# Batched one-hot tiles, bias products between transposes, three bridge steps and loads ahead of stores in a graph layer

### What does this kernel compute?

```python
# x: (50000, 256) f32; src, dst, edge_type_8: (12500,) int32, edges sorted by dst; W: (8, 256, 256); W_root: (256, 256)
h = jnp.maximum(_layernorm(x, axis=-1), 0.0)
...
seg = dst * r + edge_type
sums = jax.ops.segment_sum(h[src], seg, num_segments=n * r)
cnt = jax.ops.segment_sum(jnp.ones_like(src, dtype=x.dtype), seg, num_segments=n * r)
mean = (sums / jnp.maximum(cnt, 1.0)[:, None]).reshape(n, r, fin)
out = jnp.einsum('nri,rio->no', mean, W) + h @ W_root + bias
return x + jax.nn.relu(out)
```

### What was edited?

Four edits stand in one diff. The one-hot tiles of the sort are made for five blocks by one comparison and two multiplications with broadcast operands, instead of two fused instructions a block; one of the two pairs of a SORT step becomes a split job. The bias product of a job is cut into one product per row tile, issued between the transposes of the next job instead of ahead of the job's own products. BRIDGE has three steps instead of one, and ROOT two fewer. SyncE issues the load of a step ahead of its store.

```diff
--- before.py
+++ after.py
 EPS = 1e-05
 SORT_BLOCKS = 10
+BATCH = SORT_BLOCKS // 2
...
-SPLIT = {MSG: (2, 5), BRIDGE: (0, 1), AGG: (0, 1, 2, 3, 4, 5), ROOT: (0, 1)}
+SPLIT = {SORT: (1,), MSG: (2, 5), BRIDGE: (0, 1), AGG: (0, 1, 2, 3, 4, 5), ROOT: (0, 1)}
...
-        lengths = [self.BLOCKS // SORT_BLOCKS, 4, self.TILES // EDGE, 1, self.BLOCKS // EDGE]
+        lengths = [self.BLOCKS // SORT_BLOCKS, 4, self.TILES // EDGE, 3, self.BLOCKS // EDGE]
...
+                if st.turn is not None or st.base + UNROLL < STEPS:
+
+                    sp.dma_start(flat(xin[u]), node_rows(x, st.after(UNROLL))).then_inc(x_in[u], 16)
                 sp.dma_start(node_rows(out, st), flat(xout[u % 2])).then_inc(x_out[u], 16)
-                if st.turn is not None or st.base + UNROLL < STEPS:
-
-                    sp.dma_start(flat(xin[u]), node_rows(x, st.after(UNROLL))).then_inc(x_in[u], 16)
...
-            def one_hot_tiles(b):
-
-                wait(dve, s_perm, b - SORT_RING + 1)
-                for c, val in enumerate((cols_, colk)):
-                    ins = V.tensor_scalar(tiles2[:, b % SORT_RING, c, :], iota_f[:, 0:TEVEN], colq[:, b:b + 1],
-                                          val[:, b:b + 1], ALU.is_equal, ALU.mult)
-                ins.then_inc(s_tile, 1)
+            def batch(c):
+
+                ring = c * BATCH % SORT_RING
+                return tiles2[:, ring:ring + BATCH, 0, :], tiles2[:, ring:ring + BATCH, 1, :]
+
+            def over_tiles(cols, c):
+
+                return cols[:, c * BATCH:(c + 1) * BATCH].rearrange("p (b a) -> p b a", a=1).broadcast_to([P, BATCH, TEVEN])
+
+            def one_hot_tiles(c):
+
+                wait(dve, s_perm, (c + 1) * BATCH - SORT_RING)
+                q = iota_f[:, 0:TEVEN].rearrange("p (b q) -> p b q", b=1).broadcast_to([P, BATCH, TEVEN])
+                V.tensor_tensor(batch(c)[1], q, over_tiles(colq, c), ALU.is_equal).then_inc(s_hot, 1)
+
+            def carry_values(c):
+
+                into_src, into_key = batch(c)
+                dve.wait_ge(s_hot, c + 1)
+                V.tensor_tensor(into_src, into_key, over_tiles(cols_, c), ALU.mult)
+                V.tensor_tensor(into_key, into_key, over_tiles(colk, c), ALU.mult).then_inc(s_tile, 1)
...
-                    sort = (range((st.base + 1) * SORT_BLOCKS, min((st.base + 2) * SORT_BLOCKS, BLOCKS))
-                            if st.kind == SORT else ())
-                    for b in sort[:SORT_BLOCKS // 2]:
-                        one_hot_tiles(b)
+                    sort = range(2 * st.base + 2, 2 * st.base + 4) if st.next_kind == SORT else ()
+                    for c in sort:
+                        one_hot_tiles(c)
                     if left > 2:
                         bn(far, range(far.pairs()))
+                    for c in sort[:1]:
+                        carry_values(c)
                     split_after(st, jobs[0])
                     finish(st, jobs[0])
                     if st.kind == LINK:
                         links[st.nth()]()
-                    for b in sort[SORT_BLOCKS // 2:]:
-                        one_hot_tiles(b)
+                    for c in sort[1:]:
+                        carry_values(c)
                     if left > 2:
                         scales(far)
                     split_after(st, jobs[1])
...
-            for b in range(SORT_BLOCKS):
-                one_hot_tiles(b)
+            for c in range(2):
+                one_hot_tiles(c)
+            for c in range(2):
+                carry_values(c)
             dve.wait_ge(wa_ready, 1)
             V.tensor_tensor(wr_b[:, :, :], wr_sb[:, :, :], wr_a[:, :, :].bitcast(F32), ALU.subtract).then_inc(wb_ready, 1)
             run_steps(dve, pl, body)
...
                 pe.wait_ge(s_lane, b + 1)
-                pe.wait_ge(s_tile, b + 1)
+                pe.wait_ge(s_tile, b // BATCH + 1)
...
-            def turn(st, j):
+            def biased_in(st, j):
+
+                return 2 if j[1] is not None else 1 if st.kind == AGG else 0
+
+            def add_bias(st, j, t):
+
                 pos, pair, edge, v = j
+                if t == 0:
+                    wait(pe, fin, st.job(pos, 1 - SLOTS))
+                MM(psO[v][:, t, :], (ones3 if edge is None else ones3_agg)[:, :], bias_rows[:, :],
+                   start=(t == 0), stop=False, skip_group_check=True)
+
+            def turn(st, j, owner=None, due=None):
+                pos, pair, edge, v = j
+                parts = biased_in(owner, due) if due else 0
...
                 for t in range(1 if pair is None else 2):
                     for k in range(KC):
                         ins = nc.tensor.transpose(psT[v % 2][:, t * KC + k, :], h[v][:, t, k * P:(k + 1) * P], ident[:, :])
-                ins.then_inc(turned, 1)
+                        if t * KC + k == (KC if pair is None else 2 * KC) - 1:
+                            ins.then_inc(turned, 1)
+                        if t * KC + k < parts:
+                            add_bias(owner, due, t * KC + k)
...
                 pe.wait_ge(hT_ready, st.job(pos, 1))
-                wait(pe, fin, st.job(pos, 1 - SLOTS))
+                if st.kind == MSG and edge is not None:
+                    wait(pe, fin, st.job(pos, 1 - SLOTS))
                 if pair is not None:
-                    MM(psO[v][:, :, :], ones3[:, :], bias_rows[:, :].rearrange("p (a f) -> p a f", a=1).broadcast_to([P, 2, F]),
-                       start=True, stop=False, skip_group_check=True)
-
-
                     if st.is_split(pos):
-                        if st.turn is None and pos == 0 and st.base == pl.first[MSG]:
+                        if st.turn is None and st.base == 0:
                             pe.wait_ge(wb_ready, 1)
...
                 else:
                     u = st.slot
-                    MM(psO[v][:, 0, :], ones3_agg[:, :], bias_rows[:, :], start=True, stop=False)
                     terms = ((hT_a, wr_a), (hT_a, wr_b), (hT_b, wr_a)) if st.is_split(pos) else ((hT, wr_sb),)
                     for i, (left, right) in enumerate(terms):
                         if i == 2:
                             pe.wait_ge(hb_ready, st.nth_split(pos, 1))
                         for k in range(KC):
-                            MM(psO[v][:, 0, :], left[v % len(left)][:, k, :], right[:, k, :], start=False, stop=False)
+                            MM(psO[v][:, 0, :], left[v % len(left)][:, k, :], right[:, k, :], start=False, stop=False,
+                               skip_group_check=True)
                     if edge == 0:
                         pe.wait_ge(s_ready, st.nth(1, 1))
                         pe.wait_ge(m_in[u], st.use(16 * EDGE, 16 * EDGE, (AGG,)))
                     pe.wait_ge(carry, st.nth(EDGE, edge + 1))
...
             def body(st):
                 jobs = st.jobs()
-                turn(st, jobs[0])
                 if st.base:
                     prev = st.after(-1)
+                    turn(st, jobs[0], prev, prev.jobs()[-1])
                     product(prev, prev.jobs()[-1], {})
+                else:
+                    turn(st, jobs[0])
                 types = types_of(st) if st.kind == MSG else {}
                 if st.kind == SORT:
                     sort = range(st.base * SORT_BLOCKS, (st.base + 1) * SORT_BLOCKS)
                     for b in sort[:SORT_BLOCKS // 2]:
                         permute(b)
                 for a, b in zip(jobs[1:], jobs[:-1]):
-                    turn(st, a)
+                    turn(st, a, st, b)
                     product(st, b, types)
...
             run_steps(pe, pl, body)
             last = Step(pl, STEPS - 1)
+            for t in range(2):
+                add_bias(last, last.jobs()[-1], t)
             product(last, last.jobs()[-1], {})
```

More of the change, by code:

```diff
@@ L306, in build @@
         s_lane = sem("s_lane")
+        s_hot = sem("s_hot")
         s_tile = sem("s_tile")
@@ L402, in body @@
                     relay(st.after(-1))
-                sp.dma_start(node_rows(out, st), flat(xout[u % 2])).then_inc(x_out[u], 16)
                 if st.turn is not None or st.base + UNROLL < STEPS:
                     sp.dma_start(flat(xin[u]), node_rows(x, st.after(UNROLL))).then_inc(x_in[u], 16)
+                sp.dma_start(node_rows(out, st), flat(xout[u % 2])).then_inc(x_out[u], 16)
                 if st.kind == MSG:
@@ L1060, in product @@
                     pe.wait_ge(carry, st.nth(EDGE, edge + 1))
-                    ins = MM(psO[v][:, 0, :], smat[u % 2][:, edge, :], mbuf[u][:, edge, :], start=False, stop=True)
+                    ins = MM(psO[v][:, 0, :], smat[u % 2][:, edge, :], mbuf[u][:, edge, :], start=False, stop=True,
+                             skip_group_check=True)
                 ins.then_inc(prods, 1)
```

### What did one profiled run look like?

One profiled execution on the slowest core, in us unless ns is written; L12 is line 12 of the kernel. 1 busy time (PEld: TensorE's weight loads), 2 busy tenths in 40 slices (PEclk: granted clock), 3 DMA queues, 4 the chain that ended last, 5 costly groups with the idle time before them and its releaser, 6 DMA issues.

```text
span 814.8 us, 18808 instructions
## 1 busy us (share of the span) xinstructions
PE 737.1 (90%) x5191; PEld 684.3 (84%) x5192; DVE 667.0 (82%) x1536; ACT 545.4 (67%) x1203; POOL 462.7 (57%) x540
## 2 busy tenths in 40 slices
PE   0499998899999999999599999999999998889991
PEld 0399997789999999998499999999999988888991
DVE  4899978988888888888488888888888778789980
ACT  0334444678878888787388788888888776667760
POOL 5596715243444444424677777777777777762221
PEclk9999999999999999999799999999999999999996
DMA  5123436577777777887677777777777689897751
GB/s 193 37 102 106 149 111 224 167 243 246 245 259 227 253 254 235 259 210 242 217 234 236 237 232 233 233 236 239 239 239 239 213 280 298 291 306 255 259 213 72
DMA packets 68463, 178.53 MB, mean 219 GB/s; under 512 B 10589, under 2 KB 27128, under 8 KB 68406
## 3 DMA queue, kind: packets, MB, share of 16 engines
q1 hardware_dynamic: 48870, 126.05, 46.4%
q0 software_dynamic: 19536, 51.79, 20.3%
HBM read 100.82 MB, written 78.56 MB: 220 GB/s over the span
## 4 chain that ended last, share of the span: by engine, by line
PE 73%; DVE 10%; DMA 10%; issue 3%; SPq 2%; ACT 1%; DVEq 0%; POOL 0%; POOLq 0%; ACTq 0%
PE psO L1042 25%; PE psT L1004 13%; PE psO L1046 11%; PE psO L1056 9%; DMA xin<-in_x_dram 8%; PE psO L1061 5%; PE psR L961 5%; PE psO L1027 4%; DVE raw L637 3%; DVE hT_b L843 2%; DVE xout L861 2%; PE psO L1050 1%; DMA smat<-dsts 1%; SPq L403 1%; SPq L365 1%
## 5 line engine op out<-in xcount | busy, mean ns | idle before, releaser
L483 POOL DMA_INDIRECT xg<-in_x_dram,gidx x208 | 197.6, 950 | 196.1 <-DVE xout L861 117.9
L553 ACT ACTIVATE h<-xin,nmean,rstd 128x256 f32<-128x256 f32 x392 | 212.3, 590 | 45.1 <-DVE nmean L648 43.3
L1004 PE MATMUL psT<-ident,h 128*128 128x128 f32 x1200 | 198.9, 274 | 3.0 <-ACT h L553 2.2
L1004 PEld LDWEIGHTS psT<-ident,h 128*128 128x128 f32 x1200 | 150.9, 142 | 27.1 <-ACT h L553 2.8
L563 ACT ACTIVATE hT_a<-psT 128x512 fp32r<-128x512 f32 (+1 forms) x268 | 136.6, 510 | 47.4 <-PE psT L1004 43.0
L861 DVE SCALAR_TENSOR_TENSOR xout<-psO,xin 128x512 f32<-128x512 f32 x196 | 134.2, 685 | 33.0 <-PE psO L1042 31.7
L843 DVE TENSOR_TENSOR hT_b<-psT,hT_a 128x512 fp32r<-128x512 f32 (+1 forms) x268 | 155.2, 579 | 4.2 <-ACT hT_a L563 3.2
L637 DVE BATCH_NORM_STATS2 raw<-xin 128x6 f32<-128x512 f32 x196 | 132.8, 697 | 22.6 <-DMA xin<-in_x_dram 22.6
L523 POOL DMA_INDIRECT out_dram<-orow,oidx x99 | 97.9, 989 | 80.1 <-SPq L394 44.3
L1042 PE MATMUL psO<-wr_a,hT_a 128*128 128x256 f32 x672 | 138.7, 328 | 0.0
L548 ACT ACTIVATE h<-xg,nmean,rstd 128x256 f32<-128x256 f32 x208 | 122.8, 590 | 4.4 <-DVE nmean L648 4.4
(11 more groups left out here) (184 smaller groups left out, 965.8 us busy)
## 6 DMA issues: line engine op xcount, KB each, us to landing
xin<-in_x_dram SPq DMA_DIRECT2D x98, 512.0 KB, 4.9
out_dram<-xout SPq DMA_DIRECT2D x98, 512.0 KB
msgs<-mbuf SPq DMA_DIRECT2D x27, 512.0 KB, 6.0
smat<-dsts SPq DMA_DIRECT2D x25, 256.0 KB, 4.5
xg<-in_x_dram,gidx POOLq DMA_INDIRECT x208, 4.6
w_sb<-in_L_gnn_W_dram SPq DMA_DIRECT2D x2, 1024.0 KB, 10.0
mbuf<-msgs,midx POOLq DMA_INDIRECT x100
out_dram<-orow,oidx POOLq DMA_INDIRECT x99
```

Source lines behind the costliest of these rows:

```text
L483: nc.gpsimd.indirect_dma_start(out=xg[st.slot][:, k, :], out_offset=None, in_=x[:, :], in_offset=bass.IndirectOffsetOnAxis(ap=gidx[:, c:c ...
L553: ins = nc.scalar.activation(h[v][:, c, :], xin[u][:, t, :], ACT.Relu, scale=rstd[u][:, t:t + 1], bias=nmean[u][:, t:t + 1])
L1004: ins = nc.tensor.transpose(psT[v % 2][:, t * KC + k, :], h[v][:, t, k * P:(k + 1) * P], ident[:, :])
```

### How long did it take before?

| what | value |
|---|---|
| three runs | 813.75, 815.92 and 820.8 us, median 815.92 us |
| the profiled execution | 816.56 us, its span 814.8 us, mean granted TensorE clock 0.983 |
| busy share: TensorE, its weight loads, VectorE, ScalarE, GpSimd | 90%, 84%, 82%, 67%, 57% |
| chain that ended last | PE 73%, DVE 10%, DMA 10% (xin loads 8%) |
| TensorE busy in 60 to 120 us, in 480 to 520 us | 60.00 of 60 us, 40.00 of 40 us |
| TensorE busy in 680 to 740 us, in 740 to 800 us | 51.70 and 54.87 of 60 us |
| DMA share in 680 to 740 us | 0.88, at 294 GB/s |
| first product after the bridge waited for (hT_b, L843) | 9.3 us, once |
| chain, one AGG step (470.14 to 480.15 us) | pair: 4 transposes 0.44, bias 0.22, 12 product records 1.4 us; edge: 2 transposes 0.22, bias 0.10, 6 product records 0.71, selection (2 records, fp32) 0.43 us |
| chain, first pair at full pace after the bridge | from 405.42 us |
| the bias of a pair, L1027, 128x512 bf16 | 196 products, 383 ns each from first to last |
| the last stage | 31 steps from about 655 to 800 us |

### What did the forecast say?

It took TensorE to bound the sort and aggregation, the spread's landing the bridge, and loads the last stage. Terms of -11, -9, -4 and -2 us gave 790 us, between 774 and 804 us.

### What happened to the run time?

The kernel now needs 2.0% more time.

The changed kernel takes 831.47 us (829.59 to 836.45, 4 runs) against 815.25 us of the kernel before (4 runs): a ratio of 1.0204, with a 95% interval of 1.0152 to 1.0257. It is slower.

A forecast was written before the change was run, and what follows sets the result against it.

The forecast's parts named there:

- two more bridge steps put 8.4 us of dense work over the bridge's wait: At the bridge: two more steps put about 8.4 us of dense work over a wait of 9.2 us, -11 us.
- The 2.8 us that the prediction counted as regained from the clock: At the bridge: after TensorE's idle time a halved clock for some 5.7 us, worth about 2.8 us.
- Loads ahead of stores, given -9 us: Last stage: the load gets ahead by 0.35 us and no longer shares its flight with its own store, -9 us.
- The batched one-hot tiles, given -4 us: Sort: 20 one-hot instructions a step become six wider; one pair takes 1.43 instead of 1.72 us of TensorE, -4 us.
- That TensorE sets the pace there: Sort: TensorE is the limit, busy for all of 60 to 120 us.
- The bias products between transposes, given -2 us: Bias products keep their columns; 0.22 us of each pair stays, as transposes run at 0.11 us each, -2 us.
- The prediction's strongest way to be slower: Each alternation between transposes and bias products shows a 0.10 us weight load, some 70 us, for 860 us; slower 0.05.

### Why was the prediction wrong?

**The main cause.** Three bridge steps make the kernel slower because they put the row gathers of the aggregation behind the message gathers. With three bridge steps as the only edit the kernel took 831.68 us against 817.23 us, 14.5 us worse, where the whole change (831.47 against 815.25 us) was 16.2 us worse. With the whole change kept and those gathers merely issued at the last MSG steps it took 813.55 us. The trace of the changed kernel shows the wait itself: VectorE's row statistics stood 19.5 us for gathered rows.

**The step that failed** is the claim that two more bridge steps put 8.4 us of dense work over the bridge's wait, for -11 us. It took what ended the old wait, the spread of the destinations, as all that the aggregation needs, and counted the dense steps as free to run. Two things were left out. The gathers are tied to steps by a fixed distance of four: lengthening the bridge changes which step fetches for the first aggregation steps, and so the order of GpSimd's one queue. And VectorE makes the statistics of a step two steps ahead, in program order, so a missing gather of the second aggregation step stops the dense rows of the last bridge step too. In the changed kernel sixteen message gathers of 1.25 us each, 20 us, ran between the rows of the first and of the second aggregation step. The aggregation stage (AGG) began 26.0 us later; about 8.4 us of that are the two moved steps, and the other 17.6 us are lost.

**What the wait and the clock cost.** The idea itself was sound once the gathers were in order: with them issued ahead and stores first, the start of AGG moved by only 0.7 us although two dense steps stand in front of it, a gain of about 7.7 us (8.4 less 0.7) rather than 11, and the kernel took 808.56 us against 817.70 us. No run had the three bridge steps and the early gathers alone. A wait of 3.1 us for the rows of the very first aggregation step remained there, as they are still fetched after the last MSG step. TensorE's granted clock fell to 0.50, its level of 1.2 GHz, in the idle stretches, and the first products after each were at that level: in the changed kernel twelve product records took 2.56 us from 422.53 us on and 1.43 us from 429.01 us on. The 2.8 us that the prediction counted as regained from the clock came back only in part: with the gathers ahead and stores first, twelve records still took 2.46 us at 393.72 us, and 1.43 us from 396.83 us on.

**Loads ahead of stores, given -9 us.** The prediction took it that a load that is issued sooner also lands sooner in the last stage, and gave the other stages nothing. This step failed too, on both of its halves. Put alone on the kernel before, that order cost 4.4 us (822.05 against 817.70 us). With the gathers ahead, the kernel took 813.55 us with loads first and 808.56 us with stores first. In the last stage the load does start some 0.5 us sooner, but it does not land sooner: its median from issue to landing in that stage is 4.9 us in the kernel before and 5.5 us in the changed one, as it is over 25 loads of the changed kernel with the gathers ahead. With loads first alone the last stage gained 2.6 us by the trace (164.8 to 162.2 us), not 9. And the aggregation stage, which the sum gave nothing to, grew from 249.7 to 257.2 us. The 256 KB spread of the destinations is issued there on the same queue, after the step's load and store. It lands after 5.2 us instead of 4.5 us (medians), and VectorE, which waited for it once before (7.6 us, at the bridge), waits 13 times, 14.2 us in all. In AGG the chain that ended last runs through the spread for 9.0% of that stretch with this order alone and for 18.0% in the changed kernel, and not at all in the kernel before. The rows of the changed kernel's chain are of this kind:

```profile
485.19 5.83 DMA smat<-dsts
...
526.26 5.62 DMA smat<-dsts
```

The Trainium skill (DMA: Bandwidth & Descriptors, Queues, rings and completion order) states that each DMA engine consumes a queue's descriptors in the order of its ring. No run here tests that by itself: the same load and store stand ahead of the spread in either order, so why a store right ahead of it delays it more than a load does stays open.

**The batched one-hot tiles, given -4 us.** The sort ended at 126.1 us instead of 126.3 us; over all traces it ended at 124.9 to 126.3 us with the old tiles (three traces) and at 124.8 to 126.1 us with the new ones (five). Two small effects cancel: the first permuting product starts 2.0 us later, since it waits for four wide instructions instead of two narrow ones, and the stage then runs 1.9 us faster. These lines (the first the kernel before, the second the changed one) give first and last start:

```profile
L961 PE MATMUL psR<-tiles,lanes x200: 352/352/581, 35.2 to 120.5; 128*128 128x224 f32 x100
```

```profile
L980 PE MATMUL psR<-tiles,lanes x200: 352/352/710, 37.2 to 120.6; 128*128 128x224 f32 x100
```

That TensorE sets the pace there was read rightly: it is busy for all of 60 to 120 us in both kernels, so a lighter VectorE could give little. The term was mis-sized twice: the gain is 1.9 us instead of 4, and the late start of 2.0 us was not in it.

**The bias products between transposes, given -2 us.** The prediction's strongest way to be slower was that each change between transposes and bias products shows a weight load of 0.10 us, some 70 us in all. Neither the gain nor the loss came. In AGG the period from one pair to the next is 5.0 us in both kernels, transposes and bias products follow one another every 0.11 us, and with stores first AGG took 250.0 us with the bias between transposes against 249.7 us without. The weight loads stayed hidden at this pitch. Two pairs of runs show what the batched tiles and the cut bias products are worth together: with three bridge steps and stores first the kernel took 831.38 us with both and 831.68 us without either; with one bridge step and loads first, 821.23 us with both and 822.05 us without. That is less than 1 us, where the prediction gave them 6. What did happen, the late row gathers, was not among the prediction's rivals.

### What carries over to other kernels?

Before a stage is lengthened or shortened, list everything that is issued a fixed number of steps ahead, and work out for each which step will now issue it and what it will queue behind. When one wait ends last, look up what would end next: here the gathers stood ready only because the old step count put them in time. Before the order of two transfers on a queue is changed, look for a third one behind them and what waits for it, in every stage: here that was the spread in AGG, not the load in the last stage.

### What did the runs show of the hardware?

GpSimd slowed down beside VectorE's wide instructions with two tensor inputs. Its 128x128 comparisons for the sort took 612 ns on average before and 850 ns after; 25 of them filled 14.36 us of 60 to 80 us before, and as many filled all 20 us after (the first line the kernel before, the second the changed one, GpSimd alone: busy, count, clock, DMA share, GB/s):

```profile
60.00:80.00 20.00, 14.36 (x25) 1.00 0.36 126
```

```profile
60.00:80.00 20.00, 20.00 (x25) 1.00 0.46 146
```

In the changed kernel's trace the 58 comparisons that overlap one of VectorE's three wide instructions averaged 1031 ns, the other 42 averaged 600 ns. The Trainium skill (SBUF — State Buffer, Who interferes with whom) states that a VectorE instruction with two SBUF inputs contends with a GpSimd instruction that reads SBUF; this agrees, as the old one-hot instruction had one tensor input and the new ones have two. It cost no time here: TensorE is busy for all of 60 to 120 us in both kernels. But GpSimd's spare time in the sort, 13.2 us of waiting for TensorE before, is gone.

An indirect gather occupies GpSimd for 0.95 us and one follows another every 1.25 us, so sixteen of them hold whatever comes behind for 20 us, though the DMA engines are far from full: their share was 0.35 to 0.36 from 405 to 420 us.
